# Layers 0 and 1 of a four-layer graph network: smaller transfers, pairwise row sums and split products

## The diff under test

- `adj` comes in transfers of 1 MB (a quad: 4 blocks of 128 x 512) into a ring of six buffers (`raw`), in place of four buffers of 2 MB.
- Layer 0's row sums are three additions of pairs on VectorE for every two quads, in place of one reduction over 2 MB.
- In layer 1, and for quads 6 and 7 of each chunk of layer 0, ScalarE copies a quad to a float32r part (`high`), VectorE subtracts it from the quad (`low`), and TensorE makes three float32r products a block (`x_hi` with `high`, `x_lo` with `high`, `x_hi` with `low`), in place of one float32 product. The rows of `x` are split in the same way.
- The loops are unrolled, a chunk's tail is put between the next chunk's quads, and in layer 1 the scaling to `xn` moves from VectorE to ScalarE.

```diff
-GT = NT // GROUPS
+QT = 4
+NQD = NT // QT
+RAW = 6
+HI = 4
+HI0 = 2
+SPLIT0 = (6, 7)
...
+        def quad(l, j, q):
+            return NQD * (NC * l + j) + q
+        splits = [quad(0, j, q) for j in range(NC) for q in SPLIT0]
+        splits += [quad(1, j, q) for j in range(NC) for q in range(NQD)]
+        split_no = {g: k for k, g in enumerate(splits)}
+        N_SPLIT0 = NC * len(SPLIT0)
+        TREE = 3
+        def slot(g):
+            return (g + 4) % RAW
+        def ring(k):
+            return k % HI0 if k < N_SPLIT0 else (k - N_SPLIT0) % HI
+        def ring_before(k):
+            depth = HI0 if k < N_SPLIT0 + HI0 else HI
+            if N_SPLIT0 + HI0 <= k < N_SPLIT0 + HI:
+                return None
+            return splits[k - depth] if k >= depth else None
+        def landed(eng, g):
+            eng.wait_ge(raw_in[slot(g)], 16 * (g // RAW + 1))
...
+            def load_quad(g):
+                j, q = divmod(g % (NQD * NC), NQD)
+                if g >= RAW:
+                    sp.wait_ge(quad_mm, g - RAW + 1)
+                    if g - RAW < NQD * NC:
+                        sp.wait_ge(tree_done, TREE * ((g - RAW) // 2) + 1)
+                src = a_cols[2 * j:2 * j + 2, :, q * QT:(q + 1) * QT, :].rearrange("h p m n -> p h m n")
+                sp.dma_start(raw[:, slot(g), :, :, :], src).then_inc(raw_in[slot(g)], 16)
...
+            def aggregate(l, j, q):
+                g, o = quad(l, j, q), pair[j % 2][:, 0:CW].rearrange("p (h n) -> p h n", h=2)
+                x_hi, x_lo = (x0_hi, x0_lo) if l == 0 else (x1_hi, x1_lo)
+                if q == 0:
+                    if l == 1 and j < 2:
+                        pe.wait_ge(agg_out[0], NC - 1 + j)
+                    wait(pe, agg_out[l], j - 1)
+                if g in split_no:
+                    pe.wait_ge(low_done, split_no[g] + 1)
+                    if l == 1 and j == 0:
+                        pe.wait_ge(x1_lo_done, q + 1)
+                    if l == 0 and j == 0:
+                        pe.wait_ge(x0_lo_done, q * GROUPS // NQD + 1)
+                else:
+                    landed(pe, g)
+                    if j == 0:
+                        pe.wait_ge(x_loaded[q * GROUPS // NQD], 16)
+                for m in range(QT):
+                    t = q * QT + m
+                    d = slice(t * D, (t + 1) * D)
+                    if g in split_no:
+                        h = high[ring(split_no[g])]
+                        pe.matmul(o, x_hi[:, d], h[:, :, m, :], start=(t == 0), stop=False)
+                        pe.matmul(o, x_lo[:, d], h[:, :, m, :], start=False, stop=False)
+                        mm = pe.matmul(o, x_hi[:, d], low[:, slot(g), :, m, :], start=False, stop=(t == NT - 1))
+                    else:
+                        mm = pe.matmul(o, xa[:, d], raw[:, slot(g), :, m, :], start=(t == 0), stop=(t == NT - 1))
+                mm.then_inc(quad_mm, 1)
...
+            for j in range(NC):
+                for q in range(NQD):
+                    aggregate(0, j, q)
+                    if q == 3 and j > 0:
+                        linear(0, j - 1)
+            for j in range(NC + 1):
+                for q in range(NQD):
+                    if j < NC:
+                        aggregate(1, j, q)
+                    if q == 1:
+                        if j == 0:
+                            linear(0, NC - 1)
+                        else:
+                            linear(1, j - 1)
+                if j > 0:
+                    wait(pe, lo_done, j - 1)
+                    if j == NC:
+                        for u in range(EARLY2):
+                            scores2(0, 0, u, 0)
+                            scores2(0, 0, u, 1)
+                    pe.wait_ge(xn_done, CT * j)
+                    for i in range(CT):
+                        mm = pe.transpose(turned[2][:, i * P:(i + 1) * P], xn[:, i * P:(i + 1) * P], ident[:, :])
+                    mm.then_inc(xn_turn, 1)
...
+            def split_high(l, j, q):
+                g = quad(l, j, q)
+                if g in split_no:
+                    k = split_no[g]
+                    landed(act, g)
+                    if ring_before(k) is not None:
+                        act.wait_ge(quad_mm, ring_before(k) + 1)
+                    if l == 1 and j == 0 and q >= HI0:
+                        act.wait_ge(tree_done, TREE * GROUPS * NC)
+                        act.wait_ge(part_added, (GROUPS - 1) * NC)
+                    act.copy(high[ring(k)][:, :, :, :], raw[:, slot(g), :, :, :]).then_inc(high_done, 1)
...
+            def agg_evict(j):
+                act.wait_ge(quad_mm, quad(1, j, NQD - 1) + 1)
+                wait(act, lin_mm[1], j - 1)
+                act.copy(agg[j % 2][:, :], pair[j % 2][:, 0:CW]).then_inc(agg_out[1], 1)
+            def squares(j):
+                act.wait_ge(lin_chain[1], CHAIN01[1] * (j + 1))
+                wait(act, rn_pool, 2 * j)
+                for i in range(CT):
+                    act.activation(sq[:, i * P:(i + 1) * P], xa[:, CW * j + i * P:CW * j + (i + 1) * P],
+                                   ACT.Square, accum_out=ssq[:, 0, i:i + 1]).then_inc(sq_done, 1)
+            def unit_rows(j):
+                act.wait_ge(rn_pool, 2 * (j + 1))
+                wait(act, xn_turn, j)
+                for i in range(CT):
+                    act.activation(xn[:, i * P:(i + 1) * P], xa[:, CW * j + i * P:CW * j + (i + 1) * P], ACT.Copy,
+                                   scale=ssq[:, 2, i:i + 1]).then_inc(xn_done, 1)
+            def xn_high(j):
+                act.wait_ge(xn_turn, j + 1)
+                act.copy(xn_hi[:, CW * j:CW * j + CW], turned[2][:, :]).then_inc(hi_done, 1)
...
+                for q in range(NQD):
+                    split_high(0, j, q)
+                if j > 0:
+                    x1_high(j - 1)
...
+            for j in range(NC + 1):
+                for q in range(NQD):
+                    if q == 4 and j == 0:
+                        x1_high(NC - 1)
+                    if q == 3 and j > 0:
+                        agg_evict(j - 1)
+                    if q == 6 and j > 0:
+                        squares(j - 1)
+                    if q == 7 and j > 0:
+                        unit_rows(j - 1)
+                    if j < NC:
+                        split_high(1, j, q)
+                if j > 0:
+                    xn_high(j - 1)
...
+            def row_sums(j, k):
+                n = TREE * (GROUPS * j + k)
+                g = quad(0, j, 2 * k)
+                landed(dve, g)
+                landed(dve, g + 1)
+                wait(dve, tree_done, n)
+                dve.tensor_tensor(tree[:, :, :, :], raw[:, slot(g), :, :, :], raw[:, slot(g) + 1, :, :, :], ALU.add)\
+                    .then_inc(tree_done, 1)
+                dve.wait_ge(tree_done, n + 1)
+                dve.tensor_tensor(tree[:, :, 0:2, :], tree[:, :, 0:2, :], tree[:, :, 2:4, :], ALU.add).then_inc(tree_done, 1)
+                dve.wait_ge(tree_done, n + 2)
+                if k == 0:
+                    wait(dve, lin_mm[0], j - 1)
+                    dst = part[j % 2]
+                else:
+                    wait(dve, part_added, 3 * j + k - 2)
+                    dst = pairs[(3 * j + k) % 2]
+                dve.tensor_tensor(dst[:, :].rearrange("p (h n) -> p h n", h=2),
+                                  tree[:, :, 0, :], tree[:, :, 1, :], ALU.add).then_inc(tree_done, 1)
+            def split_low(l, j, q):
+                g = quad(l, j, q)
+                if g in split_no:
+                    k = split_no[g]
+                    dve.wait_ge(high_done, k + 1)
+                    dve.tensor_tensor(low[:, slot(g), :, :, :], raw[:, slot(g), :, :, :],
+                                      high[ring(k)][:, :, :, :].bitcast(F32), ALU.subtract).then_inc(low_done, 1)
...
+            for j in range(NC):
+                for k in range(GROUPS):
+                    if k == 1 and j > 0:
+                        agg_evict(j - 1)
+                    row_sums(j, k)
+                    if j == 0 and k == 0:
+                        dve.wait_ge(setup_dve, 1)
+                        dve.wait_ge(early_in, 16 * N_EARLY)
+                        for g in range(GROUPS):
+                            dve.wait_ge(x_loaded[g], 16)
+                            if SPLIT0:
+                                m = slice(g * N // GROUPS, (g + 1) * N // GROUPS)
+                                dve.wait_ge(x0_hi_done, g + 1)
+                                dve.tensor_tensor(x0_lo[:, m], xa[:, m], x0_hi[:, m].bitcast(F32), ALU.subtract)\
+                                    .then_inc(x0_lo_done, 1)
+                    for q in (2 * k, 2 * k + 1):
+                        split_low(0, j, q)
+                    if k == 2 and j > 0:
+                        linear_out(0, j - 1)
+                    if k == 3 and j > 0:
+                        normed(0, j - 1)
+                        x1_low(j - 1)
```

(210 more changed lines are left out.)

147 lines of the change are left out of this document (20 added, 127 removed).

## What the kernel has to compute

```python
def _L0_gnn_ref(t, x, A, alpha, W, b):
    a = alpha[0]
    A_prime = a * A
    diag = jnp.diagonal(A_prime) + (1.0 - a)
    A_prime = A_prime.at[jnp.arange(N), jnp.arange(N)].set(diag)
    out_degree = A_prime.sum(axis=1)
    inv_deg = jnp.where(out_degree == 0.0, 0.0, 1.0 / out_degree)
    x = inv_deg[:, None] * A_prime @ x
    x = x @ W.T + b
    return jax.nn.relu(x)
...
def _L1_gnn_ref(features, adj, kernel, bias):
    xw = features @ kernel
    out = adj @ xw
    return jax.nn.relu(out + bias)
...
x = _layernorm(x + _L0_gnn_ref(...))
x = _layernorm(x + _L1_gnn_ref(...))
x = _layernorm(x + _L2_gnn_ref(...))
x = _layernorm(x + _L3_gnn_ref(...))
```

## Baseline

| what | before |
|---|---|
| median of 3 runs | 2266.45 us (2264.38 to 2267.17) |
| span of the profiled execution | 2264.9 us |
| TensorE matmul busy in the span | 2152.9 us (95%) |
| VectorE busy | 1700.5 us (75%) |
| ScalarE busy | 1215.2 us (54%) |
| GpSimd busy | 636.4 us (28%) |
| mean granted TensorE clock | 0.973 |

### One profiled run, no edit

One profiled execution on the slowest core, in us unless ns is written; L12 is line 12 of the kernel. 1 busy time (PEld: TensorE's weight loads), 2 busy tenths in 40 slices (PEclk: granted clock), 3 DMA queues, 4 the chain that ended last, 5 costly groups with the idle time before them and its releaser, 6 DMA issues.

```text
span 2264.9 us, 43107 instructions
## 1 busy us (share of the span) xinstructions
PE 2152.9 (95%) x13824; PEld 1442.9 (64%) x13824; DVE 1700.5 (75%) x3479; ACT 1215.2 (54%) x1547; POOL 636.4 (28%) x384
## 2 busy tenths in 40 slices
PE   8988989998999999999899999999999999999997
PEld 3444434444788888888666666666666666666664
DVE  7999931114788888887588887887878878788785
ACT  0000000002444445453478887887878878788786
POOL 0111110001000000000554645445444545445421
PEclk9989889999999999999999999999999999999999
DMA  9565767773777777674632222122122222222200
GB/s 380 224 252 213 266 237 293 289 289 145 279 267 256 261 259 271 248 270 147 216 103 87 77 70 79 52 87 86 58 79 65 77 86 66 72 70 70 86 12 5
DMA packets 87125, 365.16 MB, mean 161 GB/s; under 512 B 8065, under 2 KB 30081, under 8 KB 66561
## 3 DMA queue, kind: packets, MB, share of 16 engines
q1 hardware_dynamic: 86272, 362.20, 45.5%
q0 software_dynamic: 768, 2.10, 0.3%
HBM read 353.78 MB, written 10.49 MB: 161 GB/s over the span
## 4 chain that ended last, share of the span: by engine, by line
PE 76%; DVE 12%; issue 7%; ACT 2%; DMA 1%; POOL 1%; DVEq 1%; SPq 1%; POOLq 0%; ACTq 0%
PE turned L725 20%; PE pair L556 11%; PE pair L706 10%; PE sums L742 10%; DVE part L1106 7%; PE turned L604 5%; PE turned L613 5%; PE sums L613 5%; PE pair L533 2%; PE pair L535 2%; PE pair L534 2%; PE sums L751 1%; DVE score L1298 1%; DVE probt L1306 1%; PE turned L663 0%
## 5 line engine op out<-in xcount | busy, mean ns | idle before, releaser
L725 PE MATMUL turned<-ident,score 128*128 128x128 f32 x4096 | 592.8, 281 | 1.6 <-ACT probt L913 1.5
L725 PEld LDWEIGHTS turned<-ident,score 128*128 128x128 f32 x4096 | 464.6, 143 | 195.7 <-issue 106.8
L904 ACT ACTIVATE score<-score,negmax 128x2048 f32<-128x2048 f32 x256 | 515.0, 2012 | 25.5 <-DVE negmax L1348 24.9
L913 ACT COPY probt<-turned 128x512 f32<-128x512 f32 x704 | 397.3, 588 | 169.9 <-PE turned L725 167.5
L706 PE MATMUL pair<-keys,qs 128*128 128x512 f32 x1024 | 374.2, 447 | 31.7 <-DVE qmax L1298 28.3
L1298 DVE CUSTOM_DVE_ANT_0 score<-pair,mask 128x1024 f32<-128x1024 f32 x256 | 311.7, 1219 | 63.6 <-issue 43.9
L1298 DVE CUSTOM_DVE_ANT_0 score<-pair,xb 128x1024 f32<-128x1024 f32 x256 | 312.0, 1219 | 29.5 <-PE pair L706 16.4
L742 PE MATMUL sums<-probt,xa 128*32 128x256 f32 x4096 | 300.2, 388 | 0.0
L1306 DVE COPY probt<-turned 128x512 f32<-128x512 f32 x320 | 219.7, 686 | 97.0 <-PE turned L725 96.5
L955 POOL TENSOR_SCALAR var_e<-mv 128x2 f32<-128x2 f32 (+1 forms) x48 | 11.0, 229 | 919.4 <-DVE mv L1239 463.2
L1009 POOL TENSOR_SCALAR mask<-rows 128x1024 bf16<-128x1024 f32 x64 | 233.1, 3642 | 111.2 <-DMA rows<-in_adj_rows 91.7
(11 more groups left out here) (128 smaller groups left out, 2284.9 us busy)
## 6 DMA issues: line engine op xcount, KB each, us to landing
cols<-in_adj_cols SPq DMA_DIRECT2D x64, 2048.0 KB, 7.3
rows<-in_adj_rows SPq DMA_DIRECT2D x32, 2048.0 KB, 7.7
cols<-in_adj_cols SPq DMA_DIRECT2D x128, 512.0 KB, 4.3
rows<-in_adj_rows SPq DMA_DIRECT2D x128, 512.0 KB, 4.4
qs<-q_dram SPq DMA_DIRECT2D x128, 64.0 KB
q_dram<-q_out SPq DMA_DIRECT2D x8, 512.0 KB, 4.7
rest_in<-rest_dram SPq DMA_DIRECT2D x16, 256.0 KB, 2.8
xa<-in_x SPq DMA_DIRECT2D x4, 512.0 KB, 11.4
```

The source lines that it names most:

```text
L725: mm = pe.transpose(turned[slot][:, m * P:(m + 1) * P], score[s % 2][:, t * P:(t + 1) * P], ident[:, :])
L904: act.activation(score[s % 2][:, m], score[s % 2][:, m], ACT.Exp, bias=negmax3[:, s % 2:s % 2 + 1], accum_out=den3[:, h, half_, i:i + 1]). ...
L913: act.copy(probt[:, 4 * q:4 * q + 4, i * P:(i + 1) * P], turned[take[s % STEPS, q][1] % 2][:, :].rearrange("p (m n) -> p m n", m=4))\
```

## Expected

The prediction took layer 0 to be bound by VectorE and layer 1 by TensorE, with layers 2 and 3 unchanged. Its sum was 2266 + 43 (layer 1) - 10 (layer 0) = 2299 us, range 2254 to 2330.

## Timing with the edit

Change in run time: +1.8%.

The changed kernel takes 2307.33 us (median of 4 runs, 2300.12 to 2311.86) against 2266.81 us: the ratio is 1.0177, with a 95% interval of 1.0157 to 1.0197. It is 40.5 us slower.

What follows compares the result with a forecast made beforehand.

Steps and rivals of the forecast that it cites:

- Layer 1's chunks drain at ScalarE's queue, 34 us a chunk against 29: Layer 1: ScalarE's waits for transposes and norm idle TensorE about 5 and 4 us; a chunk takes 34 us against 29.
- Layer 1 is 43 us longer: Layer 1 in total: with draining chunks and a lower clock after the waits, it takes 43 us more.
- Layer 0 is 10 us shorter, as a chunk takes 36 us against 37: Layer 0: VectorE's loop takes about 34 us a chunk, 36 with the clock's loss, against 37; 10 us less.
- Pairwise sums cost some 4.3 us for two transfers, against 7155 ns: Layer 0's row sums on VectorE: some 4.3 us for two quads against 7155 ns, 90 us less VectorE work.
- The splits in layer 0 take back 40 us of VectorE's time: Layer 0 on VectorE: the splits take back 40 of the 90 us that pairwise sums save.
- The way to the other side, 2196 us: Layer 1's copies run ahead, 24 us a chunk (40 less); layer 0 33 (30 less): 2196 us; faster 0.20.
- the 41 us that the split products were to save in layer 1 at best: Layer 1 on TensorE: a split quad takes 2.8 us against 3.4, so 256 products save 41 us at best.

## Looking back

### Why the prediction was right in direction, and where its steps missed

The prediction was 2299 us; 2307.33 us were measured, slower as forecast. The main cause is the order of the work that prepares the split products. In layer 1 two entries in ScalarE's queue wait for other engines (51.5 us for TensorE's transposes, 50.1 for VectorE's norm) ahead of copies that could go on. With the copy of the transposed rows put one chunk later, and VectorE's subtraction from them with it, the kernel took 2264.91 us, as fast as before the change (2266.58 us); with the squares and the scaling behind the copies too, 2254.82 us. In layer 0 the splits eat what the pairwise sums gain: without them the kernel took 2251.98 us. With both put right it took 2200.82 us, so the change holds a gain of 66 us, and these two faults cost 106.5.

- *Layer 1's chunks drain at ScalarE's queue, 34 us a chunk against 29.* Right. The two idle times of TensorE were put at 5 and 4 us and measure 4.89 and 2.78 us in one chunk of the trace, with products at the lower clock level behind the first. The eight chunks took 34.3 us each on average against 28.8; the six from the first chunk's transposes to the seventh's took 35.4.
- *Layer 1 is 43 us longer.* Right: from its first product with `adj` to its last transpose it took 287.27 us against 242.34, 44.9 more, 43.9 of them in the eight chunks. The rounded figures of the term, eight times 34 against 29, make 40.
- *Layer 0 is 10 us shorter, as a chunk takes 36 us against 37.* The total is near, layer 1 began 8.6 us earlier, but that is luck: what the step had wrong or left out cancels. A chunk took 33.4 us against 36.1, so the six between the first and the seventh product with the weights were 16.1 us shorter. The start was left out: the first chunk's split quads had TensorE idle for 19.5 us, behind the split of x and three rounds of row sums, and the first product with the weights came 24.9 us later than before (6.9 of them because eight more blocks stand ahead of it). The border to layer 1 was left out: before, TensorE waited 11.17 us for VectorE to make layer 0's last product with the weights, and only then began layer 1; now eight blocks of layer 1 come first, and from the seventh product with the weights to layer 1's first product pass 22.9 us instead of 40.3, 17.4 less. 24.9 - 16.1 - 17.4 = -8.6 us. Taking the layer's splits away brought the first product with the weights 19.6 us forward.
- *Pairwise sums cost some 4.3 us for two transfers, against 7155 ns.* Right: 4.47 us.
- *The splits in layer 0 take back 40 us of VectorE's time.* Their work is as sized (16 subtractions of 2.4 us), but they cost the kernel 55 us: the start came 19.6 us later, and a chunk took 33.4 us with them and 29.25, TensorE's own time, without. In each chunk TensorE stood idle for 3.8 to 4.3 us ahead of quad 6's products, until VectorE's subtraction was done.
- *The way to the other side, 2196 us: the copies run ahead in layer 1 (24 us a chunk), and layer 0 takes 33.* With the queue put right and layer 0 unsplit the kernel took 2200.82 us, near that sum, but by luck, as the split is another: a chunk took 28 us in layer 1 and 29.25 us in layer 0. In layer 1 ScalarE's scaling then waited 4.3 us a chunk for GpSimd; that this sets the pace isn't shown. Of the 41 us that the split products were to save in layer 1 at best, 7 were left: with both queue entries late the layer took 236.2 us, and 243.3 with float32 products in the same kernel.

### What to carry to other kernels

An engine's queue runs in order: before preparation work goes on an engine, look at every entry in its queue that waits for another engine, and put it behind the work that a later stage needs next. An optimisation is worth testing layer by layer; here layer 0 without split products reached layer 1's first product 57.7 us earlier than before the change (pairwise sums, smaller transfers and the open border together), and two split quads of eight took 49.1 of them back in the same loop. When an experiment shortens or lengthens a program, read the stages that it didn't touch too: here 45 us came from there.

### What the runs showed of the hardware

- With float32 products in layer 1 and a shorter program, VectorE idled six times for 5.2 to 5.8 us in layer 2's loop of seven rounds, while 97 packets went over an instruction queue instead of 62; with the old number of instructions put back the idle times were gone and the kernel took 2260.62 us instead of 2305.09. In each of the six pauses one packet of that queue starts, and in the changed kernel none does from 680 to 1096 us, while the loop runs. By that, the jump back had to wait for instructions, and the place of the loop in the program decides whether it has to; that these packets are VectorE's is inferred from the times. The Trainium skill, "Runtime: NRT & Kernel Launch", section "Instruction fetch mechanics", says that a taken branch whose target lies outside the two pages at hand has to fetch its target first; the trace agrees, with six idle times for six jumps back.
- GpSimd waits for VectorE's additions and subtractions of two SBUF operands. Its small step ahead of the norm took 2.07 us in every chunk of layer 1 where it took 0.23 us in the kernel before; in one chunk it ended at 412.34 us, 0.09 us after the subtraction on VectorE that ran beside it, and the same step on the squares, at 416.12 us with VectorE idle, took 0.23 us. Its additions of the partial row sums took 2549 ns on average against 1270. The Trainium skill, "SBUF — State Buffer", section "SBUF: two separate sides", says that the two engines share a port pair that one of them holds for a whole instruction; the trace agrees with it. In that chunk VectorE then stood idle for 1.25 us, until GpSimd's next step was done, ahead of the rows that the squares need.
